# Edge attention with residual norm on a graph: sort test spread over the table's chunks, x groups two chunks later with VectorE copies, node parts of 192 rows

**Profiler page.** One profiled execution on the slowest core, in us unless ns is written; L12 is line 12 of the kernel. 1 busy time (PEld: TensorE's weight loads), 2 busy tenths in 40 slices (PEclk: granted clock), 3 DMA queues, 4 the chain that ended last, 5 costly groups with the idle time before them and its releaser, 6 DMA issues.

```text
span 2059.3 us, 41234 instructions
## 1 busy us (share of the span) xinstructions
PE 1796.9 (87%) x8326; PEld 1576.5 (77%) x8326; DVE 1268.2 (62%) x3704; ACT 362.3 (18%) x1369; POOL 1542.2 (75%) x1621
## 2 busy tenths in 40 slices
PE   7599999888888888888888888888888888889886
PEld 5489998777777777777777777777777777777775
DVE  5677776656665665666656565666566665656655
ACT  3311211111111111111111111111111111111111
POOL 6777777777777777777777777777777777777775
PEclk9855555555555555555555555555555555555555
DMA  6655555444444444444444444444444444454443
GB/s 218 184 155 147 145 143 142 134 135 137 136 133 133 135 135 135 133 137 133 132 135 134 138 135 134 133 132 137 135 135 136 134 133 132 133 139 134 134 135 84
DMA packets 210712, 284.30 MB, mean 138 GB/s; under 512 B 59084, under 2 KB 142423, under 8 KB 210679
## 3 DMA queue, kind: packets, MB, share of 16 engines
q0 software_dynamic: 76864, 157.00, 27.7%
q1 hardware_dynamic: 133814, 126.94, 21.5%
HBM read 272.70 MB, written 11.00 MB: 138 GB/s over the span
## 4 chain that ended last, share of the span: by engine, by line
POOL 50%; issue 19%; PE 12%; DMA 8%; DVE 7%; DVEq 2%; SPq 1%; POOLq 1%; ACT 0%; ACTq 0%
POOL kv L439 50%; DMA kv<-kv_table,idx 8%; PE banks L901 4%; PE banks L931 3%; PE banks L919 2%; DVE score L684 2%; DVE msg L636 1%; PE banks L839 1%; DVEq L675 1%; DVE prod L654 1%; SPq L385 1%; DVE hot_bf L607 1%; PE banks L859 1%; POOLq L437 0%; DVE prod L669 0%
## 5 line engine op out<-in xcount | busy, mean ns | idle before, releaser
L439 POOL DMA_INDIRECT kv<-kv_table,idx x1580 | 1509.4, 955 | 491.2 <-issue 420.1
L901 PE MATMUL banks<-w_all,edge 97*128 97x96 f32 x3224 | 796.7, 428 | 162.0 <-DVE prod L669 155.7
L901 PEld LDWEIGHTS banks<-w_all,edge 97*128 97x128 f32 x3224 | 718.4, 327 | 192.9 <-issue 167.9
L931 PEld LDWEIGHTS banks<-hot,msg 128*104 128x104 f32 x3224 | 648.2, 292 | 97.6 <-issue 86.8
L931 PE MATMUL banks<-hot,msg 128*104 128x32 f32 x3224 | 593.2, 348 | 7.5 <-DVE msg L636 6.0
L654 DVE TENSOR_TENSOR prod<-kv,banks 128x384 f32<-128x384 f32 x395 | 218.2, 552 | 525.7 <-DMA kv<-kv_table,idx 523.5
L919 PE MATMUL banks<-q_diag,hot_t 128*128 128x384 bf16 x1209 | 466.2, 523 | 3.0 <-DMA q_diag<-q_table 1.3
L810 ACT ACTIVATE msg<-clipped 128x32 f32<-128x32 f32 x403 | 92.4, 229 | 1167.2 <-DVE clipped L698 1148.8
L669 DVE TENSOR_TENSOR prod<-prod,banks 128x384 f32<-128x384 f32 x403 | 221.6, 550 | 10.6
L919 PEld LDWEIGHTS banks<-q_diag,hot_t 128*128 128x128 bf16 x1209 | 160.3, 148 | 79.4 <-issue 72.4
L684 DVE TENSOR_REDUCE score<-prod 128x32 f32<-128x384 f32 x403 | 219.9, 546 | 0.1
(11 more groups left out here) (88 smaller groups left out, 395.1 us busy)
## 6 DMA issues: line engine op xcount, KB each, us to landing
edge<-in_edge_tiles SPq DMA_DIRECT2D x403, 192.0 KB, 2.6
q_diag<-q_table SPq DMA_DIRECT2D x1612, 18.0 KB
kv<-kv_table,idx POOLq DMA_INDIRECT x1580
kv_table<-kv_stage SPq DMA_DIRECT2D x10, 480.0 KB, 3.4
q_table<-q_parts SPq DMA_DIRECT2D x10, 360.0 KB, 2.5
x_buf<-in_x_tiles SPq DMA_DIRECT2D x10, 240.0 KB, 3.6
x_res<-in_x_nodes SPq DMA_DIRECT2D x32, 71.2 KB
out_nodes<-normed SPq DMA_DIRECT2D x32, 71.2 KB
```

What stands on the lines that cost most here:

```text
L439: nc.gpsimd.indirect_dma_start(out=kv[s][:, j, :], out_offset=None, in_=kv_table, in_offset=bass.IndirectOffsetOnAxis(ap=idx[s][:, j:j + 1 ...
L901: last = nc.tensor.matmul(e_ps[b1][:, j * DIM:(j + 1) * DIM], edge[s1][:, j * TILE:(j + 1) * TILE], w_edge, start=True, stop=True)
L931: last = nc.tensor.matmul(sum_ps[b1], msg[b1][:, j, :], hot[slot(u, -1)][:, j, :], start=(j == 0), stop=(j == GROUP_TILES - 1))
```

**Old kernel.**

| | before |
|---|---|
| median of 3 runs | 2072.1 us (2068.52 to 2072.93) |
| profiled execution, its own time | 2061.11 us |
| its span in the profile | 2059.3 us |
| TensorE matmul busy | 1796.9 us (87%) |
| GpSimd busy | 1542.2 us (75%) |
| VectorE busy | 1268.2 us (62%) |
| ScalarE busy | 362.3 us (18%) |
| granted TensorE clock, mean | 0.519 of full speed |

**Task.**

```python
Q_h = (x @ Wq + bq).reshape(N, H, D)
K_h = (x @ Wk + bk).reshape(N, H, D)
V_h = (x @ Wv + bv).reshape(N, H, D)
E = (edge_attr @ We + be).reshape(-1, H, D)
src = K_h[src_idx]
dest = Q_h[dst_idx]
score = src * dest / jnp.sqrt(jnp.asarray(D, x.dtype))
score = score * E
score = jnp.exp(jnp.clip(score.sum(-1, keepdims=True), -5.0, 5.0))
msg = V_h[src_idx] * score
wV = jax.ops.segment_sum(msg, dst_idx, num_segments=N)
Z = jax.ops.segment_sum(score, dst_idx, num_segments=N)
h_out = wV / (Z + 1e-06)
...
x = _layernorm(x + h_out, axis=-1)
```

**Change tried.**

- The sort test: the subtraction stays in chunk 3, the two reductions go to chunks 4 and 5 (both were in chunk 3), what follows them one chunk later. The clearing of `q_diag` goes from chunks 4 to 7 to the four steps after the last chunk, and the second subtraction from chunk 9 to step 10.
- The x groups begin at chunk 8 and not 6, and the copy of the flipped rows goes from ScalarE to VectorE. Q parts begin at chunk 7 and not 6.
- The indices of the `kv` gathers are loaded at chunk 2 (before: 6) and copied by ScalarE at chunk 9 (before: 6).
- Node parts have 96 x 2 = 192 rows; the rest has 106 rows, one on each partition (before: 85 x 2). Its second store is issued by ScalarE.
- The window step at the end of a pass is put into the last two groups.

```diff
-X_LAG = 6
-Q_LAG = 6
+X_LAG = 8
+Q_LAG = 7
...
-PIECE_PARTITIONS = 95
+PIECE_PARTITIONS = 96
...
-REST_PARTITIONS = (NODES - PIECES * PIECE) // PIECE_TILES
-REST_HEAD = 80
+REST_PARTITIONS = NODES - PIECES * PIECE
+REST_HEAD = 96
...
 # sync engine, chunk loop
                 if c < CHUNKS:
                     write_kv(c)
-                if c == 6:
+                if c == 2:
                     sp.dma_start(src_sb[:, X_TILES:], src[:, X_TILES:]).then_inc(src_ready, 16)
...
 # sync engine, end
-            sp.dma_start(rest[0:REST_HEAD, :], rest_buffers["normed"][0:REST_HEAD, :]).then_inc(rest_written, 16)
-            sp.dma_start(rest[REST_HEAD:REST_PARTITIONS, :], rest_buffers["normed"][REST_HEAD:REST_PARTITIONS, :]
+            sp.dma_start(out[PIECES * PIECE:PIECES * PIECE + REST_HEAD, :], rest_buffers["normed"][0:REST_HEAD, :]
                          ).then_inc(rest_written, 16)
...
 # vector engine
+            def copy_flip(g):
+                dve.wait_ge(flip_ps_ready, g + 1)
+                if g >= 1:
+                    dve.wait_ge(x_kv_ps_ready, g)
+                nc.vector.tensor_copy(x_flip[0:DIM, :], flip_ps).then_inc(flip_ready, 1)
...
+                if c == 4:
                     nc.vector.tensor_reduce(extremes[:, 0:1], rel[:, :], AX.X, ALU.min, negate=True
                                             ).then_inc(extremes_ready, 1)
+                if c == 5:
                     nc.vector.tensor_reduce(extremes[:, 1:2], rel[:, :], AX.X, ALU.max).then_inc(extremes_ready, 1)
-                if 4 <= c < 4 + SLOTS:
-                    nc.vector.memset(q_diag[c - 4][:, :, :, :], 0.0)
-                if c == 6:
+                if CHUNKS <= c < CHUNKS + SLOTS:
+                    nc.vector.memset(q_diag[c - CHUNKS][:, :, :, :], 0.0)
+                if c == 7:
                     dve.wait_ge(extremes_ps_ready, 1)
...
-                if c == 7:
+                if c == 8:
                     dve.wait_ge(flag_ps_ready, 1)
...
-                if c == 9:
+                if c == CHUNKS:
                     link(nc.vector.tensor_tensor(rel_g, dst_g, base_f[:, :].unsqueeze(2)
                                                  .to_broadcast([P, GROUPS, GROUP_TILES]), ALU.subtract))
...
+                if 0 <= c - X_LAG < X_GROUPS:
+                    copy_flip(c - X_LAG)
...
+                        if isinstance(i, int) and KV_SLOTS * i + u == GROUPS + 1:
+                            dve.wait_ge(window_step, p * 3 + (steps[0] + 2))
+                            nc.vector.tensor_copy(start_i[0:1, :], start_f[0:1, :]).then_inc(window_step, 1)
...
+                    if isinstance(i, int) and KV_SLOTS * i + u == GROUPS:
+                        nc.vector.tensor_scalar(window_ids[:, :], window_ids[:, :], float(WINDOW), None, ALU.add
+                                                ).then_inc(window_step, 1)
+                        nc.vector.tensor_scalar(start_f[0:1, :], start_f[0:1, :], float(WINDOW), float(LAST_WINDOW),
+                                                ALU.add, ALU.min).then_inc(window_step, 1)
...
 # scalar engine
-                if 0 <= c - X_LAG < X_GROUPS:
-                    copy_flip(c - X_LAG)
-                if c == Q_LAG:
+                if c == CHUNKS - 1:
                     act.wait_ge(src_ready, 16)
                     for g in range(X_GROUPS, POOL_FIRST):
                         copy_indices(g % KV_SLOTS, g)
...
+            act.wait_ge(rest_normed_ready, 1)
+            act.dma_start(out[PIECES * PIECE + REST_HEAD:NODES, :], rest_buffers["normed"][REST_HEAD:REST_PARTITIONS, :]
+                          ).then_inc(rest_written, 16)
...
 # tensor engine
-                if c == 5:
+                if c == 6:
                     pe.wait_ge(extremes_ready, 2)
...
-                if c == 6:
+                if c == 7:
                     pe.wait_ge(flag_ready, 1)
...
-            rest_acc = acc[:, PIECES * PIECE:NODES].rearrange("m (p t) -> m t p", t=PIECE_TILES)
-            for t in range(PIECE_TILES):
-                last = nc.tensor.transpose(node_ps[0:REST_PARTITIONS, t, :], rest_acc[:, t, :],
-                                           identity[0:MSG, 0:MSG])
+            last = nc.tensor.transpose(rest_ps[:, 0, :], acc[:, PIECES * PIECE:NODES], identity[0:MSG, 0:MSG])
             last.then_inc(rest_ps_ready, 1)
```

More of the change, by code:

```diff
@@ L51 @@
 assert TILES % GROUP_TILES == 0 and NODES % NODE_TILES == 0 and LAST_WINDOW + WINDOW <= NODES_PAD
-assert PIECES * PIECE + REST_PARTITIONS * PIECE_TILES == NODES and PIECES == GROUPS // KV_SLOTS - 1
+assert PIECES * PIECE + REST_PARTITIONS == NODES and PIECES == GROUPS // KV_SLOTS - 1
 def gnn_resnorm(nc, x_tiles, x_nodes, edge_tiles, src, dst, first_dst, weights, out):
@@ L138, in gnn_resnorm, with node_buffers @@
         q_rest = acc_all[:, 0:NODE_TILES * DIM].rearrange("p (t d) -> p t d", d=DIM)
[L141 to L154, removed]
+        def node_buffers(tag, n, tiles):
+            return {"x_res": sb(f"x_res{tag}", [n, tiles * DIM]),
+                    "z": sb(f"z{tag}", [n, tiles, HEADS]),
+                    "rz": sb(f"rz{tag}", [n, tiles, HEADS]),
+                    "attn": sb(f"attn{tag}", [n, tiles * DIM]),
+                    "y": sb(f"y{tag}", [n, tiles * DIM]),
+                    "stats": sb(f"stats{tag}", [n, tiles, 6]),
+                    "mean_var": sb(f"mean_var{tag}", [n, tiles, 2]),
+                    "std": sb(f"std{tag}", [n, tiles]),
+                    "rstd": sb(f"rstd{tag}", [n, tiles]),
+                    "normed": sb(f"normed{tag}", [n, tiles * DIM])}
+        piece_buffers = node_buffers("", PIECE_PARTITIONS, PIECE_TILES)
+        rest_buffers = node_buffers("_rest", REST_PARTITIONS, 1)
         piece_acc = sb("piece_acc", [MSG, PIECE_TILES, PIECE_PARTITIONS])
@@ L170, in gnn_resnorm @@
         x_kv_ps = banks[:, 6:8, 0:4 * DIM].rearrange("p a (b d) -> p a b d", d=2 * DIM)
+        rest_ps = banks[0:REST_PARTITIONS, 7, 0:MSG].rearrange("p (t m) -> p t m", m=MSG)
         node_ps = banks[0:PIECE_PARTITIONS, 7, 0:PIECE_TILES * MSG].rearrange("p (t m) -> p t m", m=MSG)
@@ L337, in _ @@
                     write_q(c - Q_LAG - 1)
-            rest_rows = x_nodes[PIECES * PIECE:NODES, :].rearrange("(p t) d -> p (t d)", t=PIECE_TILES)
+            rest_rows = x_nodes[PIECES * PIECE:NODES, :]
             sp.dma_start(rest_buffers["x_res"][0:REST_HEAD, :], rest_rows[0:REST_HEAD, :]
@@ L389, in _ @@
                 store_piece(GROUPS // KV_SLOTS)
-            rest = out[PIECES * PIECE:NODES, :].rearrange("(p t) d -> p (t d)", t=PIECE_TILES)
             sp.wait_ge(out_written, (passes * PIECES + 1) * 16)
             sp.wait_ge(rest_normed_ready, 1)
-            sp.dma_start(rest[0:REST_HEAD, :], rest_buffers["normed"][0:REST_HEAD, :]).then_inc(rest_written, 16)
-            sp.dma_start(rest[REST_HEAD:REST_PARTITIONS, :], rest_buffers["normed"][REST_HEAD:REST_PARTITIONS, :]
+            sp.dma_start(out[PIECES * PIECE:PIECES * PIECE + REST_HEAD, :], rest_buffers["normed"][0:REST_HEAD, :]
                          ).then_inc(rest_written, 16)
@@ L557, in _, with add_z, scale_sums, row_stats @@
             dve.sem_inc(windows_ready, 1)
-            def add_z(buf, n):
-                return nc.vector.tensor_scalar(buf["z"][:, :, :], node_ps[0:n, :, DIM:MSG], 1e-6, None, ALU.add)
+            def add_z(buf, ps):
+                return nc.vector.tensor_scalar(buf["z"][:, :, :], ps[:, :, DIM:MSG], 1e-6, None, ALU.add)
             def invert_z(buf):
                 return nc.vector.reciprocal(buf["rz"][:, :, :], buf["z"][:, :, :])
-            def scale_sums(buf, n):
+            def scale_sums(buf, ps, n, tiles):
                 return nc.vector.tensor_tensor(
                     buf["attn"][:, :].rearrange("p (t h d) -> p t h d", h=HEADS, d=HEAD_DIM),
-                    node_ps[0:n, :, 0:DIM].rearrange("p t (h d) -> p t h d", d=HEAD_DIM),
-                    buf["rz"][:, :, :].unsqueeze(3).to_broadcast([n, PIECE_TILES, HEADS, HEAD_DIM]), ALU.mult)
+                    ps[:, :, 0:DIM].rearrange("p t (h d) -> p t h d", d=HEAD_DIM),
+                    buf["rz"][:, :, :].unsqueeze(3).to_broadcast([n, tiles, HEADS, HEAD_DIM]), ALU.mult)
             def add_residual(buf):
                 return nc.vector.tensor_tensor(buf["y"][:, :], buf["attn"][:, :], buf["x_res"][:, :], ALU.add)
-            def row_stats(buf):
-                for t in range(PIECE_TILES):
+            def row_stats(buf, tiles):
+                for t in range(tiles):
                     last = nc.vector.bn_stats(buf["stats"][:, t, :], buf["y"][:, DIM * t:DIM * (t + 1)])
                 return last
-            def row_moments(buf):
-                for t in range(PIECE_TILES):
+            def row_moments(buf, tiles):
+                for t in range(tiles):
                     last = nc.vector.bn_aggr(buf["mean_var"][:, t, :], buf["stats"][:, t, :])
                 return last
-            def normalise(buf):
```

(23 more changed lines are left out.)

**Forecast.** GpSimd's 1580 gathers, about 1.26 us each with the gap, 1990 us in all, set the length; the change moves only their start and the tail. 5.5 + 1.5 = 7 us gain gives 2065 us, range 2060 to 2071.

**Effect.** The kernel now needs 0.51% more time.

The kernel after takes 2082.4 us, the median of 4 runs (2079.45 to 2084.82), against 2072.5 us before: ratio 1.0051, 95% interval 1.0036 to 1.0066. It is slower by 10 us.

A forecast was written before the change was run, and what follows sets the result against it.

The forecast's parts named there:

- the gate: Main loop: the gather of group 20, at 114.54 us, starts on VectorE's message of group 8, without slack.
- The first gather 5.5 us earlier: Chunk stage: 6.7 us of waits removed, counted as 5.5 us at GpSimd because the earlier index load competes with table writes.
- ScalarE's wait of 4.82 us for the indices: Chunk 7: ScalarE stands 4.82 us for the indices, holding up chunk 8; loading early and copying in chunk 9 removes it.
- the wait of TensorE behind both reductions: Chunk 4: the projection waits 1.89 us for VectorE behind both reductions; spreading them removes it.
- The main loop 5 to 6 us earlier: Main loop start: expected some 5 to 6 us earlier, so that the gain at GpSimd passes through.
- the relief of ScalarE: X steps: copies moved to VectorE relieve ScalarE, one of two grounds for a loop 5 to 6 us earlier.
- the earlier end of the chunks: Chunk stage: the chunks end earlier, the other ground for a main loop some 5 to 6 us earlier.
- The tail 1.5 us shorter: Tail: window step off the path (0.4 us), one 106-row tile halving paired operations, store on its own queue: 1.5 us.
- The other side: X groups: VectorE's added work ends them later, group 8's message 6 us late, GpSimd stands: 2076 us; chance of slower 0.06.

**Why the prediction was wrong.**

The forecast was 2065 us in a range of 2060 to 2071 us, faster by 7 us. The kernel takes 2082.4 us, 10 us more than before.

**The main cause.** The copy of the flipped x rows stands on VectorE behind the Q parts and the clearing of its step. That closes a loop over TensorE, ScalarE and VectorE, in which an x step (the projection of one group of gathered x rows) takes 4.7 to 6.1 us where it took 3.43 us before. The last x projection starts at 81.93 us in place of 66.64 us, the main loop's first message comes at 101.33 us in place of 85.97 us, 15.4 us later, and GpSimd, which had no slack at the gather of group 20, stands there for 21.1 us. With this copy alone put back on ScalarE the kernel took 2067.2 us, ratio 0.9969 to before. With the copy left on VectorE but moved ahead of the Q parts it took 2070.5 us, ratio 0.9981. With this copy alone moved, in the kernel before, it took 2084.6 us, ratio 1.0050, as slow as the whole change. (The ratios are to 2074.6 us, the kernel before as it ran with these three.) Of the 15.4 us the medians keep 10: the tail gives 1.75 us back, and the rest is not accounted for in single profiles, where the gathers behind the gate alone took 1929.7 and 1935.4 us in two of the kernel before, 1927.7 us after. The Trainium skill ("PSUM — Partial Sum Buffer", section "Engine vs sequencer instructions") says that the queues of ScalarE, VectorE and GpSimd are strict FIFO. The trace agrees with it: TensorE's flip ended at 57.2 us, and the copy, which needed nothing else, started at 58.8 us, behind a Q part that had waited 2.45 us for ScalarE.

**The first gather 5.5 us earlier: the direction was right, the size was not.** It started at 50.67 us in place of 54.58 us, 3.9 us earlier. The last table write was issued 5.95 us earlier (44.75 against 50.70 us), a little more than the 5.5 us, but it took 4.9 us to land in place of 2.8 us, and the first gather waits for that; why it landed later stays open. ScalarE's wait of 4.82 us for the indices is gone, and so is the wait of TensorE behind both reductions. New is a wait of ScalarE, 5.09 us, and of VectorE, 2.46 us, for the landing of a table write at 26.4 us. The index load, which now runs at chunk 2 beside those writes, is the likely reason: the DMA share from 20 to 30 us was 0.99, before 0.71, and the two runs that changed only the copy of the flipped rows in the kernel after have such a wait too, 6.10 and 5.19 us. No run put the load back alone, so that stays argued.

**The main loop 5 to 6 us earlier, so that the gain passes through: this is the step that failed.** It was reckoned from the relief of ScalarE and from the earlier end of the chunks, and two things were left out. The first is the order in VectorE's program, told above: it has 14.0 of the 15.4 us, for with the copy back on ScalarE the first message came at 87.31 us. The second is where the x steps went. Two of them no longer stand between the last chunks, but they do not vanish: all eight projections now come behind the last chunk's, where it was six. With the copy back on ScalarE the last chunk's projection ended 4.5 us earlier than before (45.31 against 49.77 us), two more steps of 3.43 us followed it, and the last x projection started at 69.03 us, 2.4 us later than before. So without the misplaced copy too the first message came 1.3 us later, and with the copy ahead of the Q parts 1.6 us earlier (84.36 us): in no run was the main loop 5 to 6 us earlier. With the copy back on ScalarE the kernel was some 6 us faster than before, close to the 7 us that were forecast, but not by that path, so the nearness is luck: 1.6 us of it is the tail, a part goes with a granted clock that was up in more executions, and the rest was not located. The gate itself, the gather of group 20 waiting for group 8's message without slack, was read rightly, and it is why the time lost in the x steps reached the end.

**The tail 1.5 us shorter: right.** From the start of the last gather to the end it was 15.07 us before and 13.32 us after, 1.75 us less.

**The other side.** A late end of the x groups was named as the strongest way to a slower kernel, with 6 us of lateness and 2076 us. The wait was the one that came, and it was given a chance of 0.06 and less than half of its 15 us. The reason behind it was only half right: the forecast named the amount of work on VectorE, and the run with the copy ahead of the Q parts, with the same amount, has steps of 2.79 us, so it is the order. One reason for the size is the clock. TensorE's idle time ahead of a projection grew from 1.42 to 2.3 us, and the granted clock in these steps fell from 1.00 (2.4 GHz) to between 0.5 and 0.7, so that the projection took up to 2.93 us in place of 1.57 us. An estimate from these rows: at 2.4 GHz a step of the long loop takes 4.7 us (6.04 less the 1.36 us by which the projection grew), so of the 13.8 us that the seven steps from the first x projection to the last took beyond 7 x 3.43 us, some 9 us are the order and some 5 us the clock. Both kernels with the long step show this fall; in the four profiles with the shorter steps the projections from 45 us on took 1.46 to 1.57 us, but for one of 2.87 us, which stood behind 2.65 us of idle time. The Trainium skill ("TensorE: Matmul & The Clock Gate", section "What's actually happening") has the array at 1.2 GHz by default and released by activity; in the x steps the trace agrees, the low level stands where TensorE is idle longer. In the main loop it does not: from 160 to 200 us TensorE was busy for all 40 us, before and after, and the granted clock was 0.50.

The windows of before and of after show it, first before, then after (60 to 70 us, same columns as the windows of a run have throughout: busy us and instructions of TensorE matmuls, weight loads, VectorE, ScalarE, GpSimd, then granted clock, DMA share, GB/s):

```profile
60.00:70.00 10.00, 5.37 (x32) 4.49 (x31) 4.65 (x9) 6.18 (x12) 7.74 (x8) 1.00 0.59 189
```

```profile
60.00:70.00 10.00, 6.11 (x23) 4.98 (x21) 4.33 (x10) 3.56 (x6) 8.18 (x7) 0.52 0.39 124
```

Fewer matmuls in more busy time is the clock. ScalarE's 3.56 in place of 6.18 us is less of a relief than it seems: it is 6 instructions, of two steps, in place of 12, of three, so about 1.8 us a step in place of 2.1 us. And it bought nothing, since VectorE's Q part, clearing and copy took the place of ScalarE's copy in the loop.

**What to carry to other kernels.**

When an operation moves to another engine, write down the loop of one step with the program order of that engine in it: what stands ahead of the operation, and on whom that waits. A less busy engine does not shorten a loop that now passes through one engine more; here the place of one 0.62 us copy in VectorE's program was worth 12 us by the medians (2082.4 against 2070.5 us) and 14.5 us by the ratios to before (1.0051 against 0.9981). When steps are started later, count where they end: what leaves one stage stands in the next. And look for the gate by which a start-up gain has to pass: an engine that runs ahead in a fixed number of buffers keeps an earlier start only if its consumer starts earlier too.

**What the runs showed that was not expected.**

Two profiles of one kernel, the kernel before, have their first main loop message at 85.97 and 86.14 us, and yet one ran the next groups with messages 3.05 to 3.83 us apart up to the eighth (granted clock 0.79 over 80 to 100 us) and the other at 4.15 us apart from the second on (0.50). With a consumer at the gate this alone moved GpSimd's 49th gather from 114.54 to 121.33 us. The mean length of the 1580 gathers differed too, 955 against 960 ns, which is 6.9 us. So differences of some microseconds between two single profiles of this program are not to be read as an effect of a change; the medians and the ratio are.
